# A graph layer's mixer: first layer in float16 halves, and the first tile's adjacency built among the projections

### What is the reference?

```
xn = layernorm(x)                                  # 2500 tokens x 256
aggr = segment_sum(xn[src], dst) / max(count, 1)   # 80000 edges, sorted by dst
gnn = aggr @ W_l.T + xn @ W_r.T + b_r
q, k, v = xn @ Wq + bq, xn @ Wk + bk, xn @ Wv + bv # phi(q), phi(k): linear attention, 8 heads
att = phi(q) @ (phi(k).T @ v) / (phi(q) @ sum(phi(k)))
x1 = layernorm(xn + att @ Wo + bo) * g1 + c1
x2 = layernorm(x1 + relu(x1 @ W1 + b1) @ W2 + b2) * g2 + c2     # hidden width 1024
x = x + gnn + x2
# then a routed feed-forward: the 1249 tokens with the largest weight pass through
# gelu(. @ f1 + fb1) @ f2 + fb2, and are added back
```

### What was edited?

The norm's scale and offset are put into the first layer's weights and bias, so that the tile's bare norm is turned and split into a high and a low float16 half; the weights, scaled to a common size, are split likewise by GpSimd during the projections, and the layer is three float16 products (high by high, low by high, high by low). The residual's scale and offset become two GpSimd operations per tile. The turn of the norm moves from the start of the next step into the middle of the aggregation. The edges are found and the first two groups turned at steps 10 to 13 of the projections, the first tile's eight units are built at steps 14 to 21, and the output bias is added tile by tile within the mix loop. The loads of the weights are spread out, the three loops of the projections are unrolled, and two projection buffers share banks.

```diff
+TERMS = [(wp, xp, k) for wp, xp in ((0, 0), (1, 0), (0, 1)) for k in range(DK)]
+FIND = 11
+UNIT0 = 14
...
-        w1 = sb("w1", [P, DK, H])
+        w1 = sb("w1", [P, 2, DK, H], f16)
...
-        x1t = sb("x1t", [P, DK, P])
+        x1t = sb("x1t", [P, 2, DK, P], f16)
...
# GpSimd, behind the constants
+            root = Chain(pool, s["w1r"], 5)
+            pool.wait_ge(s["w1n"], 1)
+            root(G.tensor_tensor(w1rt[:, 0:1], w1nn[:, :], minus_half[:, 0:1], ALU.pow))
...
+            for k in range(DK):
+                by = w1sg[:, k:k + 1].broadcast_to([P, H])
+                G.tensor_tensor(w1[:, 0, k, :], f1[:, k, :], by, ALU.mult).then_inc(s["w1h"], 1)
+                G.tensor_tensor(f1[:, k, :], f1[:, k, :], by, ALU.mult).then_inc(s["w1g"], 1)
+                pool.wait_ge(s["w1h"], k + 1)
+                pool.wait_ge(s["w1g"], k + 1)
+                G.tensor_tensor(w1[:, 1, k, :], f1[:, k, :], w1[:, 0, k, :], ALU.subtract).then_inc(s["w1l"], 1)
...
# GpSimd, mix loop
+                if st.real():
+                    xt = xn[:, bass.ds(st.i, 1), :].rearrange("p a f -> p (a f)")
+                    G.tensor_tensor(xt, xt, row["bo"], ALU.add).then_inc(s["xnb"], 1)
...
-                    G.tensor_tensor(x1b[:, :], x1[:, t1.par, :], row["b2"], ALU.add).then_inc(s["x1b"], 1)
+                    G.tensor_tensor(x1b[:, :], x1[:, t1.par, :], row["g1"], ALU.mult).then_inc(s["xbg"], 1)
+                    wait_apart(pool, s["xbg"], t1.done(), (s["flag"], 1))
+                    G.tensor_tensor(x1b[:, :], x1b[:, :], cb2[:, :], ALU.add).then_inc(s["x1b"], 1)
...
-            with pool.Fori(0, NT) as t:
-                xt = xn[:, bass.ds(t, 1), :].rearrange("p a f -> p (a f)")
-                G.tensor_tensor(xt, xt, row["bo"], ALU.add).then_inc(s["xnb"], 1)
...
# ScalarE, projections
+            for n in range(NT + 2):
+                qkv(Tile(n))
+                if n in (FIND, FIND + 2):
+                    source_columns((n - FIND) // 2)
...
+                if n >= UNIT0:
+                    first_adj(n - UNIT0)
...
# ScalarE, mix loop: the turned norm's high half, now at the end of a step
+                    A.activation(x1t[:, 0, :, :].rearrange("p k q -> p (k q)"), pX[:, 0:D], ACT.Copy,
+                                 scale=LO).then_inc(s["T2c"], 1)
...
# VectorE
+                if UNIT0 - 1 <= n < UNIT0 + UPB - 1:
+                    one_hots(first_block, n - UNIT0 + 1)
...
             def norm1(t):
-                V.scalar_tensor_tensor(out=x1a[:, :], in0=r1[:, :], scalar=mvs[:, 0, 0:1], in1=row["g1"], op0=ALU.subtract,
-                                       op1=ALU.mult).then_inc(s["x1c"], 1)
-                dve.wait_ge(s["x1c"], t.done())
                 dve.wait_ge(s["r1"], t.done())
...
-                V.scalar_tensor_tensor(out=x1[:, t.par, :], in0=x1a[:, :], scalar=rs[:, 0:1], in1=row["c1"], op0=ALU.mult,
-                                       op1=ALU.add).then_inc(s["x1"], 1)
+                V.tensor_scalar(x1[:, t.par, :], r1[:, :], mvs[:, 0, 0:1], rs[:, 0:1], ALU.subtract,
+                                ALU.mult).then_inc(s["x1"], 1)
+
+            def low_of_turned(t):
+                dve.wait_ge(s["T2c"], t.done())
+                V.scalar_tensor_tensor(out=x1t[:, 1, :, :].rearrange("p k q -> p (k q)"), in0=pX[:, 0:D], scalar=LO,
+                                       in1=x1t[:, 0, :, :].rearrange("p k q -> p (k q)"), op0=ALU.mult,
+                                       op1=ALU.subtract).then_inc(s["x1l"], 1)
...
# TensorE
+            def first_window(w):
+
+                pe.wait_ge(s["oh"], w + 1)
...
+                    if st.n >= UNIT0:
+                        first_window(st.n - UNIT0)
...
-                    for k in range(DK):
-                        i = T.matmul(pH[m // 4][:, (m % 4) * P:(m % 4 + 1) * P], w_sb[:, k, m * P:(m + 1) * P],
-                                     xt[:, k, :], start=(k == 0), stop=(k == DK - 1))
+                    for n, (wp, xp, k) in enumerate(TERMS):
+                        i = T.matmul(pH[m // 4][:, (m % 4) * P:(m % 4 + 1) * P], w_sb[:, wp, k, m * P:(m + 1) * P],
+                                     xt[:, xp, k, :], start=(n == 0), stop=(n == len(TERMS) - 1))
...
+                        if t1.real() and c == NT // 2 - 1:
+                            turned(t1)
```

More of the change, by code:

```diff
@@ L82, in steps, with after_first @@
         body(Tile(n))
+def after_first(t):
+    return t.j is not None or t.n > 0
 def wait(eng, sem, value):
@@ L176, in gps_layer @@
         dlast, at = over(adj_m, 0, [EP, EK, ER], i32)
-        e_d, at = over(adj_m, at, [GW, WG, RUN], i32)
+        e_d, at = over(adj_m, NT * P // 2, [GW, WG, RUN], i32)
         passed, at = over(e_m, 0, [EP, EK, NW], f16)
@@ L235, in gps_layer @@
         x1 = sb("x1", [P, 2, D])
-        x1a = sb("x1a", [P, D])
+        cb2 = sb("cb2", [P, D])
         x1b = sb("x1b", [P, D])
-        x1t = sb("x1t", [P, DK, P])
+        x1t = sb("x1t", [P, 2, DK, P], f16)
+        ln1c = sb("ln1c", [P, 2, DK])
+        w1sq = sb("w1sq", [P, 2])
+        w1tot = sb("w1tot", [P, 2])
+        w1nn = sb("w1nn", [P, 1])
+        w1rt = sb("w1rt", [P, 2])
+        w1sg = sb("w1sg", [P, DK])
+        half = sb("half", [P, 1])
         ht, at = over(hid_m, 0, [P, HK, P])
@@ L297, in gps_layer @@
         bank = [ctx.enter_context(nc.psum_tensor(f"bank{i}", [P, 512], f32)) for i in range(8)]
-        pT, pKV, pQ, pAcc = bank[0:2], bank[2:4], bank[4:6], bank[6:8]
+        pT, pKV, pQ, pE = (bank[0], bank[0]), bank[2:4], bank[4:6], (bank[7], bank[1])
+        pAcc = [bank[6][:, k * (P + 1):(k + 1) * (P + 1)] for k in range(DK)]
         pW, pG, pX, pN, pH, pY = bank[0:2], bank[2], bank[3], bank[4], bank[5:7], bank[7]
-        pS, pK = (bank[0], bank[1], bank[4]), (bank[2], bank[3], bank[5])
+        pS, pK = [[b[:, u * TPW * GW:(u + 1) * TPW * GW] for b in (bank[7], bank[7], bank[5], bank[6], bank[7])]
+                  for u in range(2)]
         pF, pR, pC, pM = (bank[0], bank[2]), (bank[7], bank[4]), bank[1], (bank[0], bank[6])
@@ L349, in _ @@
             sp.dma_start(xn[0:LAST, NT - 1, :], x[N - LAST:N, :]).then_inc(s_x[3], 16)
-            weights = {2: (wo, w_o), 3: (wl, w_l), 4: (wrr, w_r), NT - 1: (w1, w_1), NT: (w2, w_2)}
+            weights = {4: (wo, w_o), 6: (wl, w_l), 8: (wrr, w_r), 10: (w2, w_2)}
             def store(st):
@@ L362, in store @@
                     sp.dma_start(xq_d[t.i, :, D:2 * D], qp_s[:, t.par, :]).then_inc(s_sq[t.par], 16)
-                if st.j is None and st.n == 1:
+                if st.n == 1:
                     sp.dma_start(rowt[:, 2 * D:], rows[2 * D:NR * D + 1].partition_broadcast(P)).then_inc(s["rows2_in"], 16)
-                if st.j is None and st.n in weights:
+                if st.n == 2:
+                    sp.dma_start(f1[:, :, :], w_1.rearrange("(k p) n -> p k n", p=P)).then_inc(s["w1_in"], 16)
+                    sp.dma_start(ln1c[:, :, :], rows[3 * D:5 * D].rearrange("(u k p) -> p u k", p=P, k=DK),
+                                 allow_slow_non_contiguous=True).then_inc(s["ln1_in"], 16)
+                if st.n in weights:
                     w_sb, w_in = weights[st.n]
                     sp.dma_start(w_sb[:, :, :], w_in.rearrange("(k p) n -> p k n", p=P)).then_inc(s["w_in"], 16)
-            steps(sp, NT + 3, store)
+            for n in range(NT + 3):
+                store(Tile(n))
             for u in range(2):
@@ L610, in qkv @@
                     A.activation(qexp[:, :], qneg[:, :], ACT.Exp, scale=-1.0).then_inc(s["qexp"], 1)
[L611 to L617, removed]
             def block_keys(b):
@@ L643, in mix @@
                     block_keys(st.back(-1))
[L644 to L648, removed]
+                if not after_first(st):
+                    for g in range(2, WG):
+                        source_columns(g)
+                    act.wait_ge(s["scop"], WG)
+                    act.wait_ge(s["kcop"], WG)
+                if a.real() and after_first(st):
                     adj_out(a, 0)
@@ L665, in mix @@
                     relu(1)
[L666 to L669, removed]
+                if a.real() and after_first(st):
+                    for w in range(2, UPB):
                         adj_out(a, w)
+                if t1.real():
+                    act.wait_ge(s["T2"], t1.done())
+                    wait(act, s["W1"], t1.back(1).done(2))
+                    A.activation(x1t[:, 0, :, :].rearrange("p k q -> p (k q)"), pX[:, 0:D], ACT.Copy,
+                                 scale=LO).then_inc(s["T2c"], 1)
             steps(act, NT + 2, mix)
@@ L786, in qkv, with one_hots @@
                                            op0=ALU.mult, op1=ALU.subtract).then_inc(s["x16"], 1)
-                if st.j is None and st.n in between:
+                if st.n in between:
                     between[st.n]()
-            steps(dve, NT + 3, qkv)
+                if st.n in (FIND, FIND + 2):
```

(125 more changed lines are left out.)

105 lines of the change are left out of this document (70 added, 35 removed).

### Where does the old version spend its time?

How to read it: one execution, slowest core, us unless ns; L and a number is a source line. 1 busy time by engine, 2 the same in 40 slices (tenths; PEclk the granted TensorE clock), 3 DMA queues, 4 the chain that set the end, 5 groups by cost and what they waited for, 6 DMA issues and landing times.

```text
span 583.3 us, 13121 instructions
## 1 busy us (share of the span) xinstructions
PE 527.3 (90%) x4332; PEld 453.1 (78%) x4332; DVE 448.4 (77%) x1187; ACT 215.0 (37%) x630; POOL 170.7 (29%) x226
## 2 busy tenths in 40 slices
PE   1699995389999999999999999999999977999995
PEld 0467663279998899888998889988899856788884
DVE  4686565978799898998989989899899986475303
ACT  0378875224333433234332343323433111422130
POOL 1780002901223223332233322333223214302502
PEclk9989998589999999999999999999999998799999
DMA  8632234005111110111101101011010002200301
GB/s 255 231 102 85 78 132 157 1 28 172 29 56 55 39 46 28 54 54 35 46 27 54 54 33 47 27 54 54 33 48 15 28 28 66 94 0 20 99 8 36
DMA packets 29561, 36.58 MB, mean 63 GB/s; under 512 B 3480, under 2 KB 24805, under 8 KB 29402
## 3 DMA queue, kind: packets, MB, share of 16 engines
q1 hardware_dynamic: 26298, 29.90, 15.6%
q0 software_dynamic: 2128, 5.22, 2.9%
q10 hardware_dynamic: 1104, 1.06, 0.6%
HBM read 21.83 MB, written 14.32 MB: 62 GB/s over the span
## 4 chain that ended last, share of the span: by engine, by line
issue 39%; PE 25%; POOL 16%; DVE 15%; DMA 3%; POOLq 1%; ACT 1%; DVEq 0%; SPq 0%
PE bank L1433 6%; DVE oh L859 6%; PE bank L1444 5%; PE bank L1229 4%; POOL rs L525 3%; POOL xb L527 3%; POOL x1b L548 2%; POOL gxb L534 2%; PE bank L1235 2%; POOL rs L544 2%; DMA xn<-in_x 2%; POOL e L445 2%; POOL rs L531 1%; DVE xb L945 1%; PE bank L1243 1%
## 5 line engine op out<-in xcount | busy, mean ns | idle before, releaser
L859 DVE TENSOR_TENSOR oh<-iota_n,blk 128x1024 f16<-128x1024 f16 x320 | 177.4, 611 | 2.4 <-ACT blk L623 1.7
L633 ACT ACTIVATE adj<-bank 128x320 f16<-128x320 f32 x160 | 64.6, 443 | 76.9 <-PE bank L1275 76.8
L1400 PE MATMUL bank<-xn,adj 128*128 128x257 f16 x400 | 90.0, 275 | 0.0
L1402 PE MATMUL bank<-xn,adj 128*128 128x256 f16 x400 | 89.9, 274 | 0.0
L1275 PE MATMUL bank<-oh 128*128 128x80 f16 x1280 | 66.4, 205 | 16.1 <-DVE oh L859 16.1
L1275 PEld LDWEIGHTS bank<-oh 128*128 128x128 f16 x1280 | 58.5, 101 | 27.0 <-DVE oh L859 13.7
L1310 PE MATMUL bank<-x1t,w 128*128 128x128 f32 x640 | 78.1, 281 | 0.5 <-ACT x1t L647 0.5
L1320 PE MATMUL bank<-w,hid 128*128 128x256 f32 x320 | 77.1, 384 | 0.0
L1310 PEld LDWEIGHTS bank<-x1t,w 128*128 128x128 f32 x640 | 74.5, 195 | 1.5 <-ACT x1t L647 0.7
L1320 PEld LDWEIGHTS bank<-w,hid 128*128 128x128 f32 x320 | 57.8, 190 | 6.2
L654 ACT ACTIVATE hid<-bank,colt 128x128 f32<-128x128 f32 x160 | 45.6, 371 | 34.0 <-PE bank L1310 34.0
(11 more groups left out here) (196 smaller groups left out, 863.4 us busy)
## 6 DMA issues: line engine op xcount, KB each, us to landing
xq_d<-hid SPq DMA_DIRECT2D x40, 128.0 KB, 1.7
io<-xq_d SPq DMA_DIRECT2D x40, 128.0 KB, 2.2
xb_d<-xb SPq DMA_DIRECT2D x20, 256.0 KB, 2.1
io<-in_x SPq DMA_DIRECT2D x19, 128.0 KB, 2.1
out<-xb SPq DMA_DIRECT2D x19, 128.0 KB, 1.9
w<-in_w SPq DMA_DIRECT2D x2, 1024.0 KB, 5.8
f<-in_f SPq DMA_DIRECT2D x2, 1024.0 KB, 7.8
xn<-in_x SPq DMA_DIRECT2D x3, 640.0 KB, 12.0
```

Source lines behind the costliest of these rows:

```text
L633: A.activation(adj[:, a.par, :, w * WPU * W:(w + 1) * WPU * W], pW[w % 2][:, 0:WPU * KEYS].rearrange("p (d c) -> p c d", c=NT), ACT.Copy). ...
L859: i = V.tensor_tensor(oh[:, w % OH, :, :].rearrange("p e (m r) -> p e m r", r=DUP), iota_n[:, 0:n].rearrange("p (m r) -> p m r", r=DUP).un ...
L1400: T.matmul(pG[:, 0:D + 1], adj[:, a.par, c, :], xn16[:, c, D:2 * D + 1], start=(c == 0), stop=False)
L1402: i = T.matmul(pG[:, 0:D], adj[:, a.par, c, :], xn16[:, c, 0:D], start=False, stop=(c == NT - 1))
```

### What were the times without the change?

| | |
|---|---|
| median of 3 runs | 583.62 us (583.61 to 584.26) |
| the profiled execution | 585.07 us, span 583.3 us |
| TensorE matmul busy | 527.3 us (90%) |
| VectorE busy | 448.4 us (77%) |
| ScalarE busy | 215.0 us (37%) |
| GpSimd busy | 170.7 us (29%) |
| one-hots on VectorE (L859) | 177.4 us in 320 |
| first mixer layer on TensorE (L1310) | 78.1 us in 640 passes |

### What was predicted before the run?

The prediction took VectorE to pace the mix loop, with TensorE nearly as full. From 583.6 us it took 13 for the start and 3 for the last two steps, added 7 for the loop: about 575 us, range 560 to 590.

### Faster or slower?

The kernel now needs 6.8% more time.

The changed kernel takes 623.48 us (622.88 to 624.26) against 583.64 us before: slower, ratio 1.068 with the 95% interval [1.066, 1.070]. The profiled execution took 623.53 us, its span is 621.8 us.

A forecast was written before the change was run, and what follows sets the result against it.

The forecast's parts named there:

- the sum: Whole kernel: 583.6 - 13 - 3 + 7 = about 575 us, from start, last two steps and mix loop.
- The count of the matmuls: First layer in the mix loop: sixteen float16 matmuls take 0.57 us, so 24 take about 1.4, 2.3 us less a step.
- That VectorE paces the step: Mix loop: VectorE, 18.1 us a step, paces it too and gets no shorter, though TensorE does.
- VectorE's and GpSimd's added work: Mix loop: low half and slowing beside two GpSimd operations; counted 0.4 us a step, about +7 us over 18 steps.
- The norm's second half as a one-tensor operation: VectorE's step in the mix loop: this 0.89 us operation becomes perhaps 0.45 us cheaper.
- The low half: VectorE's step in the mix loop: the low half of the turned norm adds about 0.45 us.
- The start was to gain 13 us: Ahead of the mix loop: building the first tile's one-hots inside the projections and moving the GpSimd loop gains 13 us net.
- some 2.3 us of extra matmuls and perhaps 5 us of stalls: Projections: the cost, with crowding counted among the stalls, set against the gain at the start.
- The end was to gain 3 us: Last two steps: 3 us gained, since the shorter first layer lies on the chain there.
- The way to slower that was named: Added VectorE and GpSimd work costs 1.2 us a step, weight preparation leaves the start 8 us: about 594 us; slower 0.19.

### Why was the prediction wrong?

The forecast was 575 us, 560 to 590, with 0.77 on faster; the kernel took 623.5, 6.8% more than before. The whole loss is in the mix loop, where a step went from 18.20 to 20.31 us, 2.11 us in 19 intervals, which is the 40 us. The main cause is the two operations that the change adds to GpSimd's step. They run beside VectorE's one-hots and slow them, and with the low float16 half of the turned norm, which comes as VectorE's last operation of the step, they make TensorE wait twice before the first layer, and there its clock falls. With the two operations cut to one column each the kernel took 588.5 us: 35.0 of the 39.8 us were gone, by both ways. The runs divide a step so:

| per step | us | times 19 | shown by |
|---|---|---|---|
| the clock falls at the first layer | 0.78 | 15 | 20.31 to 19.53 with unread matmuls in TensorE's two waits, which kept the layer at 1.00 |
| GpSimd's two added operations beside VectorE | 1.04 | 20 | 19.53 to 18.49 with these two cut to one column in place of the unread matmuls, the clock up in both |
| the rest | 0.29 | 5 | 18.49 against 18.20 before; no run divides it |

With the low half ahead of two one-hot units, the step fell by 1.16 us to 19.15, and by a further 0.68 to 18.47 with the additions also cut: the sum is the same, but moving the low half also lets fewer one-hots run beside GpSimd (182.3 us of them in place of 188.2), so not all of the 1.16 is the clock.

- **The clock was not in the sum.** The prediction put no price on TensorE's waiting. In the changed kernel it waits twice, 1.03 us for a one-hot unit and 1.07 us for the low half, and then starts 48 matmuls; in 13 of 18 steps the granted clock fell to 1.2 GHz just there, and the layer took 4.29 us instead of 2.68 in the step shown. That time is not free: VectorE waits 1.49 us for the second layer's end in its own step, so the longer layer comes back to VectorE, which comes late with the next one-hots. That it is the clock and not the waiting is shown by the kernel with 14 unread matmuls in each of the two waits: nothing else was touched, and it went from 623.5 to 607.9 us, with the layer's busy time down from 80.3 to 59.5 us and VectorE's wait for the second layer from 23.9 to 9.0 us. Why the same waits left the clock up in 5 steps is open.

- **The count of the matmuls was half of what it is.** The prediction put the layer at 24 matmuls and 1.4 us, 2.3 us less than in float32. Three products of two blocks for each of eight blocks of hidden columns are 48, and they take 2.68 us at the full clock, 1.0 us less than the 3.67 of float32. So the spare time on TensorE was never large, and in 13 steps there was none: 4.29 is longer than 3.67. From this row, 2.68 us in 48 are 55.8 ns each, a weight load before each. The Trainium skill, "TensorE: Matmul & The Clock Gate", section "Back-to-back issue gap", gives about 56 ns for an isolated matmul of 128 columns and about 81 ns for a stream with weight loads; the trace agrees with the first and not with the second, though every matmul here has its load.

- **That VectorE paces the step was right, and the size of what is added was low.** VectorE's and GpSimd's added work was put at 0.4 us a step, 7 us in all; GpSimd's two operations alone measured 1.04, or 0.68 with the low half moved. With the additions cut and the clock up, the step is 18.49 us, and 18.47 with the low half moved as well: no gain from TensorE's shorter layer shows in the step, as forecast. The norm's second half as a one-tensor operation was to save 0.45 us; it takes 0.81 us where it took 0.89. A GpSimd addition of 0.7 us runs beside it before and after; that this is the reason was not tested. The low half, put at 0.45 us, was sized well: 0.41 us, and 0.33 to the next start.

- **VectorE beside GpSimd** was seen as a slowing of about two. Beside additions of 256 columns, four one-hots went from 2.00 to 3.07 us; beside operations of 1024 columns, one VectorE operation went from 0.42 to 2.35 us, as long as GpSimd's own (2.33). The Trainium skill, "SBUF — State Buffer", section "Who interferes with whom", says that a VectorE operation with two inputs in SBUF contends with a GpSimd operation that reads SBUF, and that the port pair they share is an exclusive lock. The 2.35 us operation agrees; in the mix loop the loss was 1.07 us beside 1.89 us of GpSimd, so not the whole of it.

- **The start was to gain 13 us and gained 0.3.** The idea was sound: with split and folding undone and the first tile still built among the projections, the first layer starts at 122.0 us instead of 137.2, and the kernel takes 576.3 us against 584.2. The step that failed is the price of preparing the weights, for which the prediction had "some 2.3 us of extra matmuls and perhaps 5 us of stalls". The offset's matmuls of one column took 6.86 us behind a wait of 2.03, and GpSimd's scaling held VectorE up to 2.35 us an operation; the first layer starts at 136.9 us, 14.9 us later than without them. Most of that is the folding of scale and offset and not the split: with the weights scaled but not split, the layer in float32, it started at 134.2 us.

- **The end was to gain 3 us**, from the shorter layer in the last two steps; the stretch behind the layer's last start is 0.5 us shorter. In the last step the layer took 5.21 us at a granted clock of 0.52, where it took 5.22 at 0.72 before.

- **The way to slower that was named** had the right place, 1.2 us a step of VectorE's and GpSimd's work and a start delayed by the weights, at 594 us. Its step is near the 1.33 us that are left with the clock held; it had no price for the clock, and still counted 8 us for the start. With the clock held by the unread matmuls the kernel took 607.9 us.

What the split itself costs: with the layer in float32, the scale still in the weights and the two GpSimd operations in place, the kernel took 595.1 us, 28.4 less than the changed one. No run here shows the split with its waits removed and its preparation made cheap at once.

### What carries over to other kernels?

Before work is taken off one engine, look for the engine that is as full beside it; here both stood at 18 us a step, and what was put on the second decided. A matmul stage that is made to wait for the last operation of another engine's step can pay twice, for the wait and for the clock that falls behind it, as in 13 of 18 steps here: look at the granted clock of that stage, not at the mean of the span. Where a change has two parts, time them apart: with the split and the folding into the weights undone, the rest of this one made the kernel 1.4% faster than before.

### What did the runs show of the hardware that was not expected?

- Two waits of 1.0 to 1.1 us with eight small matmuls between them were followed by a lower clock in 13 of 18 steps. One such wait before the layer, in the kernels with the low half moved or GpSimd's additions cut, was followed by the full clock in all 18. The same two waits did not lower it in every step: the layer at 380.93 us ran at 1.00 behind a 1.05 and a 0.92 us wait.
- 504 matmuls whose results nobody reads, 34.1 us of TensorE's time, made the changed kernel 15.6 us faster.
- Matmuls of one column, 32 passes in 6.86 us (0.21 us each), ran with a granted clock of 0.51 behind a wait of 2.03 us. The same 32 passes took 4.98 us at 0.72 in the kernel with the layer in float32; whether the wait or the single column lowers the clock is not shown.
